# Two buffers each for the scaled rows z and the transposed adjacency, with the adjacency turned one step ahead

## The edit

z gets two buffers, one for each tile of a pair, and the scaling of a tile waits for the addition of the same tile of the pair before, no longer for that of the tile just before it. In the usual run (the other, exact one is for an adjacency that isn't binary) the transposed adjacency alternates between two of the three parts of adjT that were there already. Its transpose moves in SyncE's step k from the head, for pair k-2, to behind the transposes of the sums, for pair k-1, and waits for the aggregation of two pairs back.

```diff
-        z = sb("z", [P, D], F32)
+        z = sb("z", [P, 2, D], F32)
...
+        def adjT_parts(run, k):
+
+            return slice(0, ADJ_PARTS) if run.exact else slice(k % 2, k % 2 + 1)
...
                 def turn_adj(i, k):
                     queue_ready()
                     adj_converted(run, i, k)
-                    if k >= 1:
+                    if run.exact and k >= 1:
                         sp.wait_ge(sig.agg_u_done, done(run, i, k - 1))
+                    elif k >= 2:
+                        sp.wait_ge(sig.agg_u_done, done(run, i, k - 2))
+                    turned = adjT_parts(run, k)
                     sp.dma_start_transpose(
-                        adjT[:, 0:run.parts, :, :, :].rearrange("p a t c r -> p (a t c) r"),
+                        adjT[:, turned, :, :, :].rearrange("p a t c r -> p (a t c) r"),
                         adj_b[:, 0:run.parts, :, :].rearrange("p a t j -> p (a t j)")).then_inc(sig.adj_turned, 16)
...
-                    if live(k - 2):
-                        turn_adj(i, k - 2)
                     if live(k - 3):
                         store(i, k - 3, 1)
...
                     if live(k + 1):
                         turn_sums(i, k + 1)
+                    if live(k - 1):
+                        turn_adj(i, k - 1)
...
-                    pool.tensor_tensor(x_ring[:, k % RING, t, :], x_ring[:, k % RING, t, :], z[:, :], ALU.add).then_inc(
+                    pool.tensor_tensor(x_ring[:, k % RING, t, :], x_ring[:, k % RING, t, :], z[:, t, :], ALU.add).then_inc(
                         sig.sum_ready, 1)
...
-                    act.activation(g[:, :], z[:, :], ACT.Relu, scale=-1.0).then_inc(sig.g_neg_ready, 1)
+                    act.activation(g[:, :], z[:, t, :], ACT.Relu, scale=-1.0).then_inc(sig.g_neg_ready, 1)
...
-                    if 2 * k + t >= 1:
-                        dve.wait_ge(sig.sum_ready, tile_done(run, i, k, t) - 1)
-                    dve.tensor_tensor(z[:, :].rearrange("p (h f) -> p h f", f=F),
+                    if k >= 1:
+                        dve.wait_ge(sig.sum_ready, tile_done(run, i, k - 1, t))
+                    dve.tensor_tensor(z[:, t, :].rearrange("p (h f) -> p h f", f=F),
...
-                    dve.scalar_tensor_tensor(out=z[:, :], in0=g[:, :], scalar=-1.0, in1=z[:, :], op0=ALU.add,
+                    dve.scalar_tensor_tensor(out=z[:, t, :], in0=g[:, :], scalar=-1.0, in1=z[:, t, :], op0=ALU.add,
                                              op1=ALU.max).then_inc(sig.elu_ready, 1)
```

More of the change, by code:

```diff
@@ L374, in step @@
                     if k in range(LOOP_FROM, LOOP_FROM + UNROLL):
-                        for count in (done(run, i, k), done(run, i, k + 1), done(run, i, k - 3),
+                        for count in (done(run, i, k), done(run, i, k + 1), done(run, i, k - 2 if run.exact else k - 3),
                                       tile_done(run, i, k - 3, 1), tile_done(run, i, k - 2, 0),
@@ L378, in step @@
                             sp.compute_val(count)
-                        for back in (1, 2):
-                            sp.compute_val(exact_done(i, k - back, 2) if run.exact else done(run, i, k - back, 2))
-                    if live(k - 2):
-                        turn_adj(i, k - 2)
+                        sp.compute_val(exact_done(i, k - 1, 2) if run.exact else done(run, i, k - 1, 2))
                     if live(k - 3):
@@ L1097, in aggregate @@
                                 for half in range(2):
-                                    last = pe.matmul(agg[:, half, :], adjT[:, adj_part, t, c, :],
+                                    last = pe.matmul(agg[:, half, :], adjT[:, adjT_parts(run, k).start + adj_part, t, c, :],
                                                      wh[:, k // PER_BATCH % 2, part, c, half * BANK:(half + 1) * BANK],
```

## The program it belongs to

```python
h = jnp.maximum(_layernorm(x, axis=-1), 0.0)          # x: (32, 512, 1024) f32, adj: (32, 512, 512) int32, 0 or 1
Wh = jnp.matmul(h, W)                                  # W: (1, 1024, 1024), 16 heads of 64
Wh = Wh.reshape(B, N, H, F).transpose(0, 2, 1, 3)
Wh1 = jnp.matmul(Wh, a[:, :, :F, :])
Wh2 = jnp.matmul(Wh, a[:, :, F:, :])
e = jax.nn.leaky_relu(Wh1 + Wh2, negative_slope=0.2)
att = jnp.where((adj == 0)[:, None, :, :], -9e15, e)
att = jax.nn.softmax(att, axis=-1) * adj[:, None, :, :]
h_prime = jnp.matmul(att, Wh).transpose(0, 2, 1, 3).reshape(B, N, H * F)
out = x + jax.nn.elu(h_prime)
```

## The kernel as it stood

| what | value |
|---|---|
| median of 3 runs | 1753.53 us (1752.56 to 1753.56) |
| the profiled execution, time | 1752.75 us |
| the profiled execution, span | 1750.9 us |
| TensorE busy | 1640.2 us, 94% |
| VectorE busy | 1539.4 us, 88% |
| ScalarE busy | 1053.8 us, 60% |
| GpSimd busy | 836.5 us, 48% |
| granted TensorE clock, mean | 0.984 |
| hardware DMA queue, share of 16 engines | 74.6% |
| chain that ended last | GpSimd 34% (its addition into x_ring alone 15%), VectorE 13%, TensorE 10% |

### Profiler output for the unedited kernel

One profiled execution on the slowest core, in us unless ns is written; L12 is line 12 of the kernel. 1 busy time (PEld: TensorE's weight loads), 2 busy tenths in 40 slices (PEclk: granted clock), 3 DMA queues, 4 the chain that ended last, 5 costly groups with the idle time before them and its releaser, 6 DMA issues.

```text
span 1750.9 us, 24406 instructions
## 1 busy us (share of the span) xinstructions
PE 1640.2 (94%) x7426; PEld 719.8 (41%) x7426; DVE 1539.4 (88%) x2077; ACT 1053.8 (60%) x1544; POOL 836.5 (48%) x1163
## 2 busy tenths in 40 slices
PE   2699999999999999999999999999999999999993
PEld 1244444444444444444444444444444444444441
DVE  7689999899898889989988989988989898999972
ACT  4355566666665666666656666665666666666652
POOL 1044454454455355455445445544445545554533
PEclk9899999999999999999999999999999999999997
DMA  5586777887887887888788688769778777867751
GB/s 198 115 180 150 175 172 179 197 189 174 191 197 166 181 199 167 179 196 191 173 183 189 173 196 195 168 180 197 163 184 199 186 170 199 197 163 186 175 127 68
DMA packets 593338, 309.25 MB, mean 177 GB/s; under 512 B 542864, under 2 KB 542864, under 8 KB 593040
## 3 DMA queue, kind: packets, MB, share of 16 engines
q1 hardware_dynamic: 592016, 303.11, 74.6%
q10 hardware_dynamic: 1152, 4.19, 0.6%
HBM read 105.91 MB, written 67.11 MB: 99 GB/s over the span
## 4 chain that ended last, share of the span: by engine, by line
POOL 34%; issue 32%; DVE 13%; PE 10%; SPq 3%; DMA 2%; ACT 1%; POOLq 1%; DVEq 0%; ACTq 0%
POOL x_ring L501 15%; PE u_left L1043 4%; POOL floor L459 4%; POOL rstd L438 4%; PE agg L1098 3%; POOL var_eps L430 3%; POOL den L496 2%; DVE stats L776 2%; POOL root L435 2%; PE mixed L1043 2%; SPq L355 2%; DMA hT_lo<-blocks 1%; DVE blocks L790 1%; DVE z L931 1%; SPq L350 1%
## 5 line engine op out<-in xcount | busy, mean ns | idle before, releaser
L501 POOL TENSOR_TENSOR x_ring<-x_ring,z 128x1024 f32<-128x1024 f32 x128 | 360.4, 2815 | 418.7 <-DVE z L938 418.7
L1098 PE MATMUL agg<-wh,adjT 128*128 128x512 f16 x2048 | 466.5, 381 | 17.9 <-DMA adjT<-adj_b 13.9
L1043 PE MATMUL u_left<-m_hi,hT_hi 128*128 128x512 f16 x1024 | 392.5, 383 | 39.7 <-ACT mixed L592 17.0
L1043 PE MATMUL u_left<-m_lo,hT_hi 128*128 128x512 f16 x1024 | 391.8, 383 | 0.0
L1043 PE MATMUL u_left<-m_hi,hT_lo 128*128 128x512 f16 x1024 | 391.8, 383 | 0.0
L563 ACT ACTIVATE blocks_hi<-blocks 128x1024 f16<-128x1024 f32 (+1 forms) x192 | 227.8, 1187 | 179.3 <-DVE blocks L793 179.1
L1098 PEld LDWEIGHTS agg<-wh,adjT 128*128 128x128 bf16 x2048 | 197.1, 98 | 273.5 <-DVE z L931 25.6
L801 DVE TENSOR_TENSOR blocks<-blocks,blocks_hi 128x1024 f16<-128x1024 f32 (+1 forms) x192 | 264.2, 1377 | 0.1
L647 ACT ACTIVATE g<-z 128x1024 f32<-128x1024 f32 x128 | 131.6, 1028 | 219.2 <-DVE z L931 218.9
L931 DVE TENSOR_TENSOR z<-agg,factor 128x1024 f32<-128x1024 f32 x128 | 156.1, 1220 | 119.0 <-POOL x_ring L501 105.3
L430 POOL TENSOR_TENSOR var_eps<-mv,eps_col 128x2 f32<-128x2 f32 x64 | 65.3, 1020 | 399.8 <-DVE mv L783 399.8
(11 more groups left out here) (89 smaller groups left out, 2232.1 us busy)
## 6 DMA issues: line engine op xcount, KB each, us to landing
x_ring<-in_x SPq DMA_DIRECT2D x64, 1024.0 KB, 6.0
out<-x_ring SPq DMA_DIRECT2D x128, 512.0 KB, 3.1
adj_in<-in_adj SPq DMA_DIRECT2D x64, 512.0 KB, 4.1
wh<-in_L_gnn_W ACTq DMA_DIRECT2D x8, 512.0 KB, 9.2
hT_hi<-blocks_hi SPq DMA_TRANSPOSE x192, 5.0
hT_lo<-blocks SPq DMA_TRANSPOSE x192, 4.8
x_ring<-in_L_gnn_a SPq DMA_DIRECT2D x1, 1024.0 KB, 6.9
adjT<-adj_b SPq DMA_TRANSPOSE x64, 3.9
```

The source lines that it names most:

```text
L501: pool.tensor_tensor(x_ring[:, k % RING, t, :], x_ring[:, k % RING, t, :], z[:, :], ALU.add).then_inc(sig.sum_ready, 1)
L1043: last = pe.matmul(bank, hT_part[:, slot, c, :], m_part[:, m, c, :], start=(start and c == 0 and hT_part is hT_hi and m_part is m_hi), sto ...
L1098: last = pe.matmul(agg[:, half, :], adjT[:, adj_part, t, c, :], wh[:, k // PER_BATCH % 2, part, c, half * BANK:(half + 1) * BANK], start=( ...
```

## Measured

New time over old: 0.9709, so faster.

The changed kernel takes 1701.8 us (median of 4, 1700.76 to 1703.44) against 1753.05 us before: a ratio of 0.9709, with a 95% interval of 0.9692 to 0.9726. That is 51 us less. The profiled execution took 1701.25 us, with a span of 1699.4 us against 1750.9 us.

A forecast was written before the change was run, and what follows sets the result against it. The prediction took TensorE to set the steady pace, 25.3 us busy of a 25.8 us step, VectorE nearly as full. Of about 25 us idle, perhaps 22 us won off 1753.05 us gave 1731 us, range 1712 to 1752 us.

The forecast's parts named there:

- VectorE's round comes under TensorE's: Steady part: a second z buffer removes the wait for GpSimd's addition, cutting VectorE's round from 26.1 to about 24 us, under TensorE's 25.3.
- About 25 us of idle time over the steady part, of which 22 us would be won: TensorE, steady part: idle 6.55 us in 400 to 800 us and 3.09 in 1200 to 1600, about 25 overall; perhaps 22 won.
- a cost of stalls inside the busy time: TensorE, steady part: refilling after a stall costs some time inside the busy time, on top of about 25 us idle; no size given.
- The two stretches that the forecast used: TensorE's idle time, read in 400 to 800 us (6.55 us) and in 1200 to 1600 us (3.09 us).
- 13.9 us of waits for the adjacency: The aggregation's wait for the adjacency, 13.9 us, which turning the adjacency a step ahead was to take away.
- ScalarE held up by the earlier transpose, up to 26 us slower: Transpose delays ScalarE's normalisation 0.4 us a step more than VectorE gains: 64 steps add 26 us, about 1780 us; slower overall 0.13.
- The 3 us that the forecast deducted for it: From about 25 us to perhaps 22 won, since the transpose goes ahead of the x load and the last blocks' transposes.

## Looking back

### Why the prediction was right about the direction and wrong about the size

The main cause of the 51 us is VectorE's wait for GpSimd's addition, 105.3 us over 60 steps, which the second buffer of z takes away: with z alone in two buffers the kernel took 1707.4 us against 1753.6 us, which is 46 us, and with one z but half of the addition left out it took 1710.3 us. The adjacency adds 5.6 us on top of two z buffers (1707.4 to 1701.8 us, from two sets of runs); alone it wins 2.7 us.

Up to the start of the last pair's second product (the first into the bank `mixed`) 40.1 us were won, and behind it, at the end, 11.4 us. A step is the time from one pair's start of that product to the next one's.

- **VectorE's round comes under TensorE's: right.** In 1200 to 1600 us before, VectorE was busy 23.3 us a step (365.61 us over 15.67 steps of 116 matmuls); with 1.8 us of wait for the addition and some 0.5 us of small gaps that makes the 25.5 to 25.6 us that the steps took. Without that wait it needs 23.8 to 23.9 us, less than TensorE's 25.04, and it now waits 1.1 us a step for TensorE. In steps 5 to 8, where VectorE has one more reduction of 2.27 us, the steps before were 27.6 us long, 2.0 us longer than later ones: VectorE was the pacer there too. After the change its round with that reduction is 26.2 us, which is 23.9 and 2.27 us.

- **About 25 us of idle time over the steady part, of which 22 us would be won: the step that failed.** This term was too small: 40.1 us were won up to the last pair, 34.6 of them in steps 9 to 63 and 8.2 in steps 5 to 8, while 2.7 were lost ahead of pair 4. The forecast took TensorE's busy time, 25.3 us a step, for its floor; it named a cost of stalls inside the busy time, but gave it no number. A matmul is recorded as 0.38 us long, while in 1200 to 1600 us after the change, where TensorE has no gap, 1855 of them start in 400 us, one every 0.2156 us. So a stall of up to 0.16 us before a matmul leaves no gap in the record: of 30 matmuls that began over 0.25 us behind the one before them in 400 to 800 us before, only 18 show one. TensorE's floor here is the count times the interval: 116 x 0.2156 = 25.0 us. In 400 to 800 us, 1801 matmuls need 388.3 us, so 11.7 us were lost there, where the idle time said 6.55.

  The two stretches that the forecast used held the better number: their mean step of 25.64 us less 25.0, over the 55 steps from 9 to 63, is about 35 us. Nor do their idle times, 6.55 and 3.09 us, give 25 us by themselves, but 20 us over 1680 us; with the stretch between them (9.24 us) it is 26.

  The Trainium skill's page "Trainium Kernel Development and Optimization", under "Reading a trace", calls matmul busy time a bad measure of the distance to the roofline, since matmuls are pipelined, and counts the busy share of weight loads among the good ones; this trace agrees, with weight loads rising from 174.74 to 180.84 us where the matmuls rose from 1801 to 1851.

- **13.9 us of waits for the adjacency: the wrong stretch.** The forecast counted them into what the steady part would win, yet 12.0 us of them stood in two waits at the end (3.96 and 8.05 us), and it had no term for the end. The change won 11.4 us there. Neither part does that alone: with z alone the end is 3.8 us shorter, and waits of 3.79 and 6.92 us for adjT remain; with the adjacency alone it is 3.7 us shorter, and waits of 5.47 and 3.43 us for z take their place. Two chains of waits stood in parallel, and each hid a part of the other.

- **ScalarE held up by the earlier transpose, up to 26 us slower: a real cost, far too large.** With the adjacency alone, ScalarE's wait for the last blocks' transposes doubled (58.3 to 126.8 us) and the last pair came 2.4 us later. With two z buffers the cost up to the last pair is 1.4 us (40.1 us won, where z alone wins 41.5). It lies ahead of pair 4: the two kernels that turn the adjacency a step ahead reach that pair's start at 153.92 us (both parts) and 152.86 us (adjacency alone), the four that don't at 150.94 to 151.56 us (one profiled execution each). From pair 4 to the last the full change takes 1485.4 us and z alone 1486.6 us, so in the steady part the earlier transpose costs nothing once VectorE has time to spare. Why it costs 2.6 us at the start was not taken apart. The 3 us that the forecast deducted for it were about right in kind; the 25 us that they were deducted from were too few.

What stays open: steps 20, 32, 33 and 44 took 113.24 us together before and 104.29 us after. In steps 20, 32 and 44 before, VectorE sat 4.33, 4.30 and 4.56 us for no reason that the profile shows, and it has such waits after too (11.5 us in three, 13.2 us before). They come 12 steps apart, where the loop of 12 unrolled steps starts over; that the loop causes them is not shown. That time to spare absorbs a part of them fits the numbers, but no run took them apart.

### What to carry to other kernels

Set each engine's round beside the others': work plus the waits that its own buffers force on it. An engine at 88% whose main wait is for a buffer can be the pacer of another at 94%, and a second buffer is then worth the difference of the rounds per step, here in most steps 0.5 us (25.58 to 25.08 us) of a 1.8 us wait. For TensorE take count times issue interval as the floor, not its busy time. Cost the end of a pipeline by itself: there waits can stand in parallel, as here, and taking one away may win little until its neighbour goes too.

### What the runs showed of the hardware that was not expected

GpSimd's addition of the same 128x1024 tile takes two different times, by where it falls. Its timeline in the changed kernel:

```profile
956.68 3.35 POOL L507 TENSOR_TENSOR x_ring<-x_ring,z 128x1024 f32<-128x1024 f32 x1 [1.85 <-DVE z L944]
...
966.23 2.37 POOL L507 TENSOR_TENSOR x_ring<-x_ring,z 128x1024 f32<-128x1024 f32 x1 [2.46 <-DVE z L944]
```

and with half of the addition left out:

```profile
956.54 2.27 POOL L501 TENSOR_TENSOR x_ring<-x_ring,z 128x512 f32<-128x512 f32 x1 [1.85 <-DVE z L938]
...
966.08 1.28 POOL L501 TENSOR_TENSOR x_ring<-x_ring,z 128x512 f32<-128x512 f32 x1 [2.46 <-DVE z L938]
```

The difference is 0.98 and 0.99 us, the same for the whole and the half tile, as of a fixed delay and not of a slower rate. In the kernel before, the longer one (957.13 us, 3.34 us) starts 0.08 us behind a VectorE instruction of 1.23 us that reads `right` and `wh`, both in SBUF; the shorter one (967.28 us, 2.35 us) runs beside VectorE's statistics, which read `x_ring` alone. The Trainium skill's page "SBUF — State Buffer", section "Who interferes with whom", says that a VectorE instruction with two SBUF inputs contends with a GpSimd instruction that reads SBUF. It also says that the order of issue decides which of the two is blocked. The rows agree with that, and so do those of a smaller GpSimd instruction in the kernel before, which makes `den` of 128x32: it took 0.25 us at 935.84 us, ahead of a VectorE instruction of 1.22 us that reads `right` and `a_sum` (both in SBUF, from 936.09 us), but 1.11 and 1.20 us at 910.30 and 961.84 us, 0.30 and 0.12 us behind that instruction. No run here moved the VectorE instruction, so the cause is not shown. By these rows about 1 us of the 1.7 us that VectorE waited for the addition was a delay that fits VectorE's own instruction just ahead of it.
